# A transformer block with two expert layers: attention's first batch prepared in halves, and the last group of heads with its query halves in turned order

**Profile.** How to read it: one execution, slowest core, us unless ns; L and a number is a source line. 1 busy time by engine, 2 the same in 40 slices (tenths; PEclk the granted TensorE clock), 3 DMA queues, 4 the chain that set the end, 5 groups by cost and what they waited for, 6 DMA issues and landing times. The chain is left out here.

```text
span 1113.9 us, 18812 instructions
## 1 busy us (share of the span) xinstructions
PE 841.7 (76%) x6183; PEld 444.1 (40%) x6183; DVE 589.3 (53%) x1193; ACT 509.5 (46%) x827; POOL 546.7 (49%) x681
## 2 busy tenths in 40 slices
PE   8359999903378889888788888887886407999970
PEld 8338787802012223323222223332231305787850
DVE  6922121164577778877766876878770302333320
ACT  6223434302057766677545875567655102434320
POOL 3046454256045643555464563732227151777776
PEclk9879999956579999989898997999997657999995
DMA  7115656324532153233332327222101014654422
GB/s 201 57 26 151 204 144 206 103 67 121 124 82 58 33 168 83 53 81 99 103 97 70 58 45 160 81 67 55 27 2 59 19 39 118 117 83 101 58 24 20
DMA packets 101727, 96.39 MB, mean 87 GB/s; under 512 B 13923, under 2 KB 78592, under 8 KB 101632
## 3 DMA queue, kind: packets, MB, share of 16 engines
q1 hardware_dynamic: 81600, 75.75, 24.1%
q0 software_dynamic: 18688, 19.04, 10.4%
q10 hardware_dynamic: 1344, 0.42, 0.2%
HBM read 51.30 MB, written 44.89 MB: 86 GB/s over the span
## 5 line engine op out<-in xcount | busy, mean ns | idle before, releaser
L1656 DVE TENSOR_REDUCE m_blk<-banks 128x8 f32<-128x1024 f32 (+1 forms) x320 | 350.7, 1114 | 119.0 <-PE banks L1369 114.0
L1598 ACT ACTIVATE pt<-banks 128x1024 f32<-128x1024 f32 (+3 forms) x384 | 298.7, 811 | 168.9 <-PE banks L1349 167.0
L1395 PE MATMUL banks<-pt,vs 128*32 128x512 f32 (+3 forms) x1536 | 174.7, 530 | 10.8 <-POOL pt L1893 9.6
L1893 POOL TENSOR_SCALAR_AFFINE_SELECT pt<-pt 128x512 f32<-128x512 f32 x128 | 81.7, 639 | 190.7 <-ACT pt L1598 190.3
L1349 PE MATMUL banks<-qb,kp 64*128 64x512 bf16 (+3 forms) x768 | 134.3, 349 | 51.4 <-DVE m_blk L1656 39.1
L607 POOL DMA_INDIRECT out_dram<-ys,ids x80 | 125.5, 1569 | 68.9 <-issue 37.0
L1369 PE MATMUL banks<-kp,qa 64*128 64x128 bf16 (+3 forms) x1152 | 126.0, 294 | 37.6 <-DMA kp<-k_stack 13.8
L749 POOL DMA_INDIRECT xe<-xn_rows,slot_tok x80 | 80.0, 1000 | 104.8 <-DVE slot_tok L888 41.3
L1369 PEld LDWEIGHTS banks<-kp,qa 64*128 64x128 bf16 x1152 | 44.3, 98 | 160.9 <-ACT pt L1598 80.9
L1002 ACT ACTIVATE he<-banks,b_up 128x512 f32<-128x512 f32 (+1 forms) x96 | 57.9, 616 | 87.7 <-PE banks L1085 87.5
L1349 PEld LDWEIGHTS banks<-qb,kp 64*128 64x128 bf16 x768 | 37.6, 95 | 149.4 <-DVE m_blk L1656 83.1
(11 more groups left out here) (259 smaller groups left out, 916.8 us busy)
## 6 DMA issues: line engine op xcount, KB each, us to landing
bucket<-zero SPq DMA_DIRECT2D x16, 660.0 KB, 5.4
q_stack<-qp SPq DMA_DIRECT2D x24, 256.0 KB
k_stack<-kq SPq DMA_DIRECT2D x24, 256.0 KB
qa<-q_stack SPq DMA_DIRECT2D x32, 192.0 KB, 3.6
kp<-k_stack SPq DMA_DIRECT2D x32, 192.0 KB, 4.5
qb<-q_stack SPq DMA_DIRECT2D x32, 192.0 KB, 3.4
xb<-bucket SPq DMA_DIRECT2D x8, 660.0 KB, 4.9
y_slots<-ye SPq DMA_DIRECT2D x16, 256.0 KB, 2.6
```

What stands on the lines that cost most here:

```text
L1395: i = nc.tensor.matmul(o_bank[VW * h:VW * h + VW, q:q + w], vs[par][:, kb, h, :], pt[u % PTS][:, h, 0:w], start=u in (0, T), stop=u in (T ...
L1598: nc.scalar.activation(pt[u % PTS][:, 2 * pair:2 * pair + 2, 0:w], ring[SLOT["score", 2 * u + pair]][:, :, 0:w], ACT.Exp, scale=SCALE).the ...
L1656: nc.vector.tensor_reduce(dst, ring[slot][:, :, 0:blocks * P].rearrange("p s (j k) -> p s j k", k=P), AX.X, ALU.max).then_inc(m_done, 1)
L1893: nc.gpsimd.affine_select(out=v, in_=v, compare_op=ALU.is_ge, fill=0.0, base=0, pattern=[[0, HS], [1, P]], channel_multiplier=-1).then_inc ...
```

**Old kernel.**

| what | value |
|---|---|
| time, median of 3 runs | 1109.39 us (1107.14 to 1113.77) |
| the profiled execution's own time, and its span | 1115.67 us, 1113.9 us |
| granted TensorE clock, mean | 0.878 of full speed |
| TensorE busy | 841.7 us (76%) |
| VectorE, ScalarE, GpSimd busy | 589.3, 509.5, 546.7 us |
| TensorE busy, 313 to 832 us (the sweep up to the last group) | 442.4 of 519 us |
| TensorE busy, 860 to 1114 us (tail and second expert layer) | 169.0 of 254 us |

**Task.**

```python
x = x + 0.5 * ffn(layernorm(x))          # x: 4 batches x 1024 tokens x 128
x = x + attn(layernorm(x))               # 16 heads of 8, causal
x = x + 0.5 * ffn(layernorm(x))

def ffn(x):     # 8 experts, top 2, capacity int(1.25 * 4096 * 2 / 8) = 1280
    logits = x @ gate_w
    ...         # softmax over the two largest; rank of a token within its expert, by cumsum over all tokens
    h = gelu(exp_batches @ c_fc + fc_bias)
    exp_out = h @ c_proj + proj_bias
    return einsum('nec,ecd->nd', cb_weight, exp_out)

def attn(x):
    q, k, v = x @ wq.T + bq, x @ wk.T + bk, x @ wv.T + bv
    w = softmax(where(causal, q @ k.T / sqrt(8), -inf))
    return (w @ v) @ wo.T + bo
```

**Change tried.** There are three edits and some things that follow from them.

1. The preparation of batch 0 goes by halves of 512 tokens: sums, layer norm, projection and split of the first half come before the second half's gathered rows are added. GpSimd no longer waits for x before the first gather, and it computes the first half's 1/sqrt(variance) after 12 of the 16 gathers. The stores to the stack are made twice, for heads 0 to 3 and then for heads 4 to 15, and the first loads of q and k come between.
2. In the last group alone the first query half comes first (4 units, then the second half's 8). Its context, output projection, moments and layer norm are issued under the units of the second half (units 6 to 10), and the tail routes the two halves one after the other, each with 8 scatters. The tail's TensorE results all go through one PSUM bank, where they took four before.
3. The loop over batches 1 and 2 is written out in place of a loop on the device. In the masked row maxima, the matmul that adds the causal mask comes after the scores and not before them.

```diff
...
-    def unit_queries(u):
-        hf, kb = UNITS[u]
+    UNITS_LAST = UNITS[T:] + UNITS[:T]
+
+    def units_of(last):
+        return UNITS_LAST if last else UNITS
+
+    def second_from(last):
+        return T // 2 if last else T
+
+    def unit_queries(u, last=False):
+        hf, kb = units_of(last)[u]
         q0 = max(hf * HALF, kb * P)
         return q0, (hf + 1) * HALF - q0
...
-    PRO = ["x_t0", "x_t1", "q0", "q1", "k0", "k1", "v0", "v1", ("max1", 0)]
+    PRO = ["x_t0", "q0", "k0", "v0", "x_t1", "q1", "k1", "v1", ("max1", 0)]
...
-    TAIL = [("ctx0", NG - 1), "o_t0", "o_t1", "o_p0", "o_p1", "r_t0", "r_t1", "r_lg", "r_rk"]
+    TAIL = ["r_t0", ("ctx1", NG - 1), "r_lg0", "o_t1", "o_p1", "r_rk0", "r_t1", "r_lg1", "r_rk1"]
...
-                with eng.Fori(1, B - 1) as b:
+                for b in range(1, B - 1):
...
-                def store_first_stacks():
+                def store_first_stacks(h0, h1, done):
 
                     for j in range(3):
                         for which, stack, order in ((0, q_stack, Q_PART), (1, k_stack, K_PART)):
-                            if j == 0:
-                                sp.wait_ge(part_one, 2 * which + 2)
-                            elif j == 1:
-                                sp.wait_ge(rest_ok, 2 * which + 2)
-                            else:
-                                sp.wait_ge(split_ok, 2 * which + 2)
+                            sp.wait_ge((part_one, rest_ok, split_ok)[j], 3 + which)
                             for c in range(len(order)):
                                 if order[c] == j:
                                     dst = stack[0:NH * KS, :].rearrange("(h c d) n -> c h d n", h=NH, d=DH)[c]
-                                    sp.dma_start(dst, parts[which][j][:]).then_inc(stack_st, 16)
+                                    sp.dma_start(dst[h0:h1], parts[which][j][h0 * DH:h1 * DH, :]).then_inc(done, 16)
...
-                store_first_stacks()
-                wait_apart(sp, stack_st, STORES)
+                store_first_stacks(0, HS, stack0_st)
+                sp.wait_ge(stack0_st, STORES)
                 wait_apart(sp, cleared, 2)
                 load_q(qa[0], 0, 0, qa_ld[0])
                 load_k(0, 0)
                 load_q(qb[0], 0, 0, qb_ld[0])
+                store_first_stacks(HS, NH, stack_st)
+                wait_apart(sp, stack_st, STORES)
                 load_q(qa[1], 0, 1, qa_ld[1])
                 load_k(0, 1)
...
+                        if is_last(b, g) and u == 6:
+                            context(at[("ctx0", g)], n, 0)
+                        if is_last(b, g) and 7 <= u <= 8:
+                            out_task({"o_t0": at["l_t0"], "o_p0": at["l_p0"]}, ("o_t0", "o_p0")[u - 7], b)
...
                 for name in PRO[:-1]:
                     norm_task(pro_at, name, 0)
...
-                context(tail_at[("ctx0", NG - 1)], NG * B - 1, 0)
-                for name in TAIL[1:]:
-                    out_task(tail_at, name, B - 1)
+                for name in TAIL:
+                    if name == ("ctx1", NG - 1):
+                        context(tail_at[name], NG * B - 1, 1)
+                    elif name in ("o_t1", "o_p1"):
+                        out_task(tail_at, name, B - 1)
+                    else:
+                        late_task(name)
...
+                def first_sums(half):
+
+                    chain, var_ok = (f_chain, f_var) if half == 0 else (n_chain, n_stat)
+                    ts = slice(half * HB, half * HB + HB)
+                    dve.wait_ge(x1_ok, half + 1)
+                    for t in range(half * HB, half * HB + HB):
+                        i = nc.vector.bn_stats(n_st[:, t, :], x1[:, t, :])
+                    i.then_inc(chain, 1)
+                    dve.wait_ge(chain, 1)
+                    for t in range(half * HB, half * HB + HB):
+                        i = nc.vector.bn_aggr(n_mv[:, t, :], n_st[:, t, :])
+                    i.then_inc(chain, 1)
+                    dve.wait_ge(chain, 2)
+                    nc.vector.tensor_scalar(n_var[:, ts], n_mv[:, ts, 1], EPS, None, ALU.add).then_inc(var_ok, 1)
+
+                def first_norm(half):
+                    if half == 0:
+                        dve.wait_ge(f_rstd, 1)
+                    else:
+                        dve.wait_ge(n_rstd, 1)
+                    for t in range(half * HB, half * HB + HB):
                         i = nc.vector.tensor_scalar(xn[:, t, :], x1[:, t, :], n_mv[:, t, 0:1], n_rs[:, t:t + 1],
                                                     ALU.subtract, ALU.mult)
-                    i.then_inc(n_done, 1)
+                    i.then_inc(f_norm if half == 0 else n_done, 1)
...
+                        if is_last(b, g) and u == 6:
+                            context(at[("ctx0", g)], n, g, 0)
+                        if is_last(b, g) and u == 8:
+                            add_out({"o_p0": at["l_p0"]}, "o_p0", b)
+                            late_moments(0, at["l_p0"])
+                            late_norm(0)
+
+                def late_moments(half, use):
+                    ts = slice(half * HB, half * HB + HB)
+                    dve.wait_ge(c_evac, use + 1)
+                    for t in range(half * HB, half * HB + HB):
+                        i = nc.vector.bn_stats(stat[:, t, :], x2[:, t, :])
+                    i.then_inc(l_mom, 1)
+                    dve.wait_ge(l_mom, 2 * half + 1)
+                    for t in range(half * HB, half * HB + HB):
+                        i = nc.vector.bn_aggr(mv[:, t, :], stat[:, t, :])
+                    i.then_inc(l_mom, 1)
+                    dve.wait_ge(l_mom, 2 * half + 2)
+                    nc.vector.tensor_scalar(var_e[:, ts], mv[:, ts, 1], EPS, None, ALU.add).then_inc(l_var, 1)
+
+                def late_rows(half):
+                    return rows_l[:] if half == 0 else rows[0][:, HB:T, :]
+
+                def late_norm(half):
+                    ts = slice(half * HB, half * HB + HB)
+                    if half == 1:
+                        dve.wait_ge(rows_free, B)
+                    dve.wait_ge(l_rstd, half + 1)
+                    dst = late_rows(half)
+                    nc.vector.tensor_copy(dst[:, :, C_ID], tok_id[:, ts])
+                    for t in range(HB):
+                        n = half * HB + t
+                        i = nc.vector.tensor_scalar(dst[:, t, 0:D], x2[:, n, :], mv[:, n, 0:1], rstd[:, n:n + 1],
+                                                    ALU.subtract, ALU.mult)
+                    i.then_inc(l_rows, 1)
...
+                first_x1(0)
+                first_sums(0)
+                first_norm(0)
                 norm_task(pro_at, "q0", 0)
+                norm_task(pro_at, "k0", 0)
+                first_x1(1)
+                first_sums(1)
+                third_part(0, 0)
+                third_part(1, 0)
+                norm_task(pro_at, "v0", 0)
+                first_norm(1)
                 norm_task(pro_at, "q1", 0)
-                third_part(0, 0)
-                norm_task(pro_at, "k0", 0)
+                norm_task(pro_at, "k1", 0)
                 third_part(0, 1)
-                norm_task(pro_at, "k1", 0)
-                third_part(1, 0)
                 third_part(1, 1)
-                norm_task(pro_at, "v0", 0)
                 norm_task(pro_at, "v1", 0)
...
+                step0, step1 = (Steps(dve, l_chain[i], 0, 99) for i in range(2))
+                context(tail_at[("ctx1", NG - 1)], NG * B - 1, NG - 1, 1)
+                late_top2(0, step0)
+                add_out(tail_at, "o_p1", b)
+                late_moments(1, tail_at["o_p1"])
+                late_rank(0, step0)
+                late_norm(1)
+                late_top2(1, step1)
+                late_rank(1, step1)
+                dve.wait_ge(c_evac, tail_at["r_rk1"] + 1)
                 router_windows(dve, win2, 0)
...
+                def late_rstd(half):
+                    hs = slice(half * HB, half * HB + HB)
+                    pool.wait_ge(l_var, half + 1)
+                    nc.gpsimd.tensor_tensor(rstd[:, hs], var_e[:, hs], half_neg[:, hs], ALU.pow).then_inc(l_rstd, 1)
+
+                def late_scatter(half):
+                    pool.wait_ge(l_idx, half + 1)
+                    for k in range(TOPK):
+                        for t in range(HB):
+                            src = rows_l[:, t, :] if half == 0 else rows[0][:, HB + t, :]
+                            nc.gpsimd.indirect_dma_start(
+                                bucket[:, :], bass.IndirectOffsetOnAxis(ap=late_ix[half][:, k, t:t + 1], axis=0), src, None,
+                                bounds_check=E * 4 * CAP - 1, oob_is_err=False).then_inc(scattered[0], 16)
...
-                        if u in MASKED:
+                        if u in masked_of(is_last(b, g)):
                             mask(n, u)
+                        if is_last(b, g) and u == 4:
+                            bias_x2(b)
```

(123 more changed lines are left out.)

174 lines of the change are left out of this document (105 added, 69 removed).

**Outcome.** Change in run time: -2.6%.

The changed kernel takes 1080.65 us (median of 4, 1077.7 to 1084.8) against 1109.54 us before (median of 4): a ratio of 0.9738 with a 95% interval of 0.9693 to 0.9784, so 29 us less, faster. The predicted 1087 us (1078 to 1097) holds the time, but the gain was put at 22 us. A second series on another chip gave 1080.73 us, ratio 0.9686 (0.9644 to 0.9728).

What follows compares the result with a forecast made beforehand. The prediction took two serial stretches, in which every engine waits on small steps, as what counts: the preparation before the sweep and the tail after it. 1109.4 - 8 (preparation) - 14.5 (tail) = 1087 us, range 1078 to 1097.

Steps and rivals of the forecast that it cites:

- The tail: After the last group: first half already normalized, its eight scatters under the second half's routing; about 49 us becomes 34, 14 to 15 saved.
- VectorE's chain to the second half's indices: In the tail: VectorE's serial chain of two routings with logits, put at about 24 us to the second half's indices.
- The last group: Attention's last group: three masks behind three scatters each, 3.8 us apiece, at its start; expected to end where it does now.
- The loop: In the sweep: writing the loop out changes no step that ends a wait, so the sweep keeps its length.
- The preparation: Before the sweep: gathers without the wait for x, halves and smaller stores save together about 8 us, all on the path.
- The split: In the preparation: first half's norm and projection lie under the second's gathers, so the split ends about 3 us earlier.
- the stores: In the preparation, from split to first load of q: stores of four heads instead of sixteen save about 5 us.
- The mask's matmul: In the sweep: reordering the mask matmul changes no step that ends a wait, so the sweep keeps its length.
- The strongest way to the other side: Interleaved masks and one PSUM bank stretch the last group 15 us, second stores crowd loads; near 1112 us; slower had chance 0.02.

**Why the total was near and not all of its steps were.**

The change made the kernel 29 us faster (1109.54 to 1080.65). The main cause is the tail after attention's last group of heads, 12.8 us, in which GpSimd's first eight scatters now run under the routing of the second half of the tokens. Next comes the loop over batches 1 and 2, written out, with 8.7 us. The preparation reaches attention's first score 4.7 us earlier, and the group before the last takes 1.2 us less at equal clock. By the traces that is 27.4 of the 29 us.

The times don't bear out every term. On one chip the loop written out alone took 9.3 us off (1112.31 to 1102.98), and the turned last group, the tail and the new order of the mask's matmul together, with the old preparation, another 21.4 (to 1081.57); the tail and the group before the last account for 13.5 of these. About 8 us, seen in the sweep (the 16 groups of attention) as better granted clock, have no shown cause, and the new order of the mask's matmul, which was not run alone, is a possible one.

- **The tail, right in mechanism, a little too large in size.** The prediction put 14 to 15 us on normalizing the first half under the last group and letting its eight scatters run under the second half's routing. From the last copy of o_sb to the last scatter it takes 34.82 us where it took 47.64: 12.8 us. With the first eight scatters held back until both halves were routed, that stretch took 43.67 us and the kernel 1091.16 us, against 1081.57 us on the same chip with them let go early (there with the old preparation). So 8.9 us of it are overlapped scatters and 4.0 us the shorter chain. The step that was mis-sized is VectorE's chain to the second half's indices: it was put at 24 us and takes 25.9 to the second half's first scatter (842.97 to 868.84). The first eight scatters were over 0.8 us before that, so they are hidden in full.
- **The last group, right.** It was expected to take as long as before, although three masks would now stand behind three of the previous batch's scatters each. From its start to the last copy of o_sb it takes 32.76 us (32.80 before); TensorE waits 7.3 us for masks in five waits where it waited 7.8 in one.
- **The loop, wrong.** The failed step was that the sweep keeps its length, as writing out the loop over batches 1 and 2 changes nothing that ends a wait. With that line alone the kernel took 1102.98 us against 1112.31 (ratio 0.9908, 0.9876 to 0.994). The way back of the loop stands in the trace of before, as 5.35 us at 583 us in which TensorE waited for "issue" alone, but in none of the rows that the prediction rests on, and the profile's page names no such wait of TensorE's matmuls. At nearly equal clock the three groups at the ends of the passes take 104.06 us with the loop and 95.40 without.
- **The preparation, right in the split, too large in the stores.** It was put at 8 us, 3 from the earlier split of q and k and 5 from storing four heads and not sixteen before the first load. The split is 3.1 us earlier (the last one of k comes 44.0 us after attention's first memset, and 47.2 before). The step that was mis-sized is the stores: from that split to the first load of q it takes 8.7 us where it took 10.6, so 1.9 us and not 5. The smaller stores do take less time to issue, 7.7 us against 11.0 (from the first to the end of the last issue). To the first score 4.7 us are left. Two of the edits there don't add: dropping the gather's wait for x brought the last split 4.9 us forward in the unchanged kernel, but 1.0 us with the halves, where the second half's addition stands behind the first half's work in VectorE's queue and no longer waits for its gathers. How much of the 4.7 us lasts to the end the times don't settle: with the old preparation in the changed kernel the ratio was 0.9729, between the changed kernel's own 0.9738 and 0.9686, and putting only the wait for x back gave 1081.22 against 1080.73 us.
- **The mask's matmul, right at equal clock.** Its new order was expected to change no step that ends a wait: groups that were granted 1.00 take 30.02, 31.44 and 31.71 us with the old order and the loop written out, and 30.06, 31.40 and 31.75 with the new one. Whether it bears on the clock that the sweep is granted was not tried alone.
- **The strongest way to the other side**, a last group stretched by 15 us and loads crowded by the second stores, did not come. The second loads of q are issued at 290.88, 13 us before the first score.

That the total came so near is in part luck. The missed loop (8.7 us) is larger than the whole miss of the total (6 us, 1087 against 1080.65), since the tail and the preparation were taken for 5 us too much (22.5 against 17.5).

The loop shows in the profile too, in the DMA packets that fetch instructions. Over the whole span they fell from 50 and 45 packets (0.82 and 0.37 MB) to 46 and 29 (0.75 and 0.24 MB), and to the same 46 and 29 with the loop alone written out. The instructions in the trace fell as well, from 18812 to 17157 by that edit, so the totals alone don't show that code was fetched twice. The queues on the page of before and of the changed kernel:

```profile
q8 instruction: 50, 0.82, 0.3%
q14 instruction: 45, 0.37, 0.1%
```

```profile
q8 instruction: 46, 0.75, 0.3%
q14 instruction: 29, 0.24, 0.1%
```

In the 12 us around the way back, 580 to 592 us, the kernel before moved 9 of these packets, and in none of 26 other stretches of 12 us in its sweep more than 2; the written-out one moved 1 in its 578 to 590 us. So a way back that fetches its code again fits all that was seen, but which engine's code came in those packets was not shown. The Trainium skill, in the section "ISA Cache" of the page "Advanced Engine Details and Errata", gives an engine's instruction cache lines of 16 KB (256 instructions). The packets of q8 agree in size, 0.82 MB over 50 being 16 KB. The same page of the Trainium skill, under "Control Flow Timing", prices a compare-and-branch at about 108 ns. By that price the branch itself would be the small part of TensorE's gap at the way back, which was 5.35 us in one trace and 2.96 us in another; no run here shows the branch alone.

**What to carry to other kernels.**

A device loop of two passes over a long body is worth writing out as an experiment of its own: here it cost 7 to 14 us of 1112. Look in the trace at the first instruction of each pass, on every engine, for idle time that only "issue" ends. Two edits that both shorten one chain may not add: ask what each step waits for once the other edit is in. Here the early gathers were worth 4.9 us while an addition waited for them, and 1.0 us once it stood in a queue behind other work. In a serial tail, split the work so that the queue of slow issues (here scatters every 1.28 us on GpSimd) starts with the first half: 8.9 of the tail's 12.8 us came from there, and 4.0 from the shorter arithmetic. And run each edit alone, also one that should cost nothing: the reordered mask matmul was not, and so 8 us stay open.

**What the runs showed of the hardware that was not expected.**

The way back of the loop stopped not TensorE alone. In the kernel before with one edit, the gathers' early start, and the loop still in place, TensorE was idle for 2.96 us, VectorE for 5.19 and GpSimd for 5.03 us, all ended by "issue":

```profile
579.04 0.39 PE L1349 MATMUL banks<-qb,kp 64*128 64x512 bf16 x2 [2.96 <-issue]
...
582.02 2.36 DVE L1656 TENSOR_REDUCE m_blk<-banks 128x8 f32<-128x1024 f32 x2 [5.19 <-issue]
...
583.68 1.90 POOL L1914 TENSOR_TENSOR gy<-gy,y_w 128x1024 f32<-128x1024 f32 x1 [5.03 <-issue]
```

And the sweep's length varies by up to 8 us between traces of kernels with the same code for the sweep (498.48 us with the old preparation, 506.44 in the changed kernel, from the maxima of the first group to those of the last), and the groups that differ differ in granted clock: the first group of batch 2 took 32.63 us where it was granted 1.00 and 34.32 us where it was granted 0.95.
